# Graph layer and mixture of experts on one core: b3 is split once and added by a matmul, gate and silu are multiplied from PSUM

## What was changed

The load and broadcast of b3 for each tile is gone. b3 (8 x 768) is loaded whole, twice, to partitions 0 to 7 and 32 to 39; GpSimd scales it by 1024 and splits it into a high part (partitions 0 to 7) and a low part (32 to 39), ahead of the scatter of the last chunk. It also builds `pick_b3`, 64 x 1024, which for expert e has 16 in rows e and 32 + e of its 128 columns. In each third of a tile, TensorE runs one more matmul, of 64 rows and 256 columns, that adds the expert's scaled b3 row to g in PSUM; TensorE reads one more register from the table for it. VectorE multiplies silu(h) by g straight from PSUM, in two pieces, and the separate product over 768 columns is gone. The third row of the table holds 128 times the expert's number instead of the number.

```diff
-        b3_in = tu[:, free:free + 2 * UN * F].bitcast(F32).rearrange("p (s f) -> p s f", s=UN)
+        BL = 32
+        b3_raw = tu[:, free:free + 2 * F].bitcast(F32)
+        free += 2 * F
+        b3_parts = tu[0:2 * BL, free:free + F]
+        free += F
+        pick_b3 = tu[0:2 * BL, free:free + E * P]
...
# SyncE, after the loads of the expert weights
+            sp.wait_ge(sum_mm, 2 * KD * NC)
+            for at in (0, BL):
+                sp.dma_start(b3_raw[at:at + E, :], b3[:, :]).then_inc(b3_arrived, 16)
             sp.wait_ge(pad_built, 1)
...
-            def load_b3(t, s):
-                e = sp.value_load(table[:, 2, bass.ds(t, 1)], min_val=0, max_val=E - 1)
-                sp.dma_start(b3_in[:, s, :], b3[bass.ds(e, 1), :].rearrange("a f -> (a f)").partition_broadcast(P)
-                             ).then_inc(b3_arrived[s], 16)
...
                     load_tile(s, start_of(t + UN))
-                    load_b3(t + UN, s)
...
-            for t in range(UN):
-                load_b3(t, t)
# GpSimd
             nc.gpsimd.memset(pad[:, 0:D + 1], 0.0).then_inc(pad_built, 1)
+            nc.gpsimd.memset(b3_parts, 0.0)
+            step.wait_for(nc.gpsimd.memset(pick_b3, 0.0))
+            picks = pick_b3.rearrange("p (e w) -> p e w", e=E)
+            for at in (0, BL):
+                step.wait_for(nc.gpsimd.affine_select(out=picks, in_=picks, compare_op=ALU.not_equal, fill=S_ACT,
+                                                      base=-at, pattern=[[-1, E], [0, P]], channel_multiplier=1))
+            pool.wait_ge(b3_arrived, 32)
+            for at in (0, BL):
+                src = b3_raw[at:at + E, :]
+                step.wait_for(nc.gpsimd.tensor_scalar(src, src, S_W, None, ALU.mult))
+                ins = nc.gpsimd.tensor_copy(b3_parts[at:at + E, :], src)
+            step.wait_for(ins)
+            nc.gpsimd.tensor_tensor(b3_parts[BL:BL + E, :], b3_raw[BL:BL + E, :], b3_parts[BL:BL + E, :],
+                                    ALU.subtract).then_inc(b3_ready, 1)
+            pool.wait_ge(b3_ready, 1)
 
             scatter(NC - 1, False)
# TensorE
-                        pe.wait_ge(gated_ready, 2 * t + (i - 1))
+                        pe.wait_ge(act_ready, 2 * t + (i - 1))
...
+                    if k == 0:
+                        mm(psum[:, m, FP:2 * FP], pick_b3[:, bass.ds(pick, P)], b3_parts[:, m * FP:(m + 1) * FP],
+                           start=False, stop=False)
...
                 p = place_of(t)
+                pick = pe.value_load(table[:, 2, bass.ds(t, 1)], min_val=0, max_val=(E - 1) * P)
...
             pe.wait_ge(table_ready, 1)
+            pe.wait_ge(b3_ready, 1)
# VectorE
-            def gate_g(t, s, nth):
-
-                dve.wait_ge(b3_arrived[s], 16 * nth + 16)
+            def activate(t):
+                if not (isinstance(t, int) and t == 0):
+                    dve.wait_ge(fa_lo, t)
                 for i, (lo, hi) in enumerate(HG):
-
                     dve.wait_ge(silu_ready, 2 * t + (i + 1))
...
-            def activate(t):
-
-                dve.wait_ge(gated_ready, 2 * t + 2)
-                if not (isinstance(t, int) and t == 0):
-                    dve.wait_ge(fa_hi, t)
-                v.scalar_tensor_tensor(out=act_f, in0=gated, scalar=S_ACT, in1=silu_h,
-                                       op0=ALU.mult, op1=ALU.mult).then_inc(act_ready, 1)
+                    cols = slice(lo * FP, hi * FP)
+                    v.scalar_tensor_tensor(out=act_f[:, cols].rearrange("p (m w) -> p m w", w=FP),
+                                           in0=psum[:, lo:hi, FP:2 * FP], scalar=S_ACT / S_SUM,
+                                           in1=silu_h[:, cols].rearrange("p (m w) -> p m w", w=FP),
+                                           op0=ALU.mult, op1=ALU.mult).then_inc(act_ready, 1)
```

More of the change, by code:

```diff
@@ L236, in moe_gnn_kernel @@
         free = 2 * KD * N
-        b3_in = tu[:, free:free + 2 * UN * F].bitcast(F32).rearrange("p (s f) -> p s f", s=UN)
-        free += 2 * UN * F
+        BL = 32
[4 more added lines that the diff above has]
+        pick_b3 = tu[0:2 * BL, free:free + E * P]
+        free += E * P
         pad = tu[:, free:free + 2 * ROW].bitcast(F32)
         free += 2 * ROW
-        silu_h, gated, act_f = (rb[:, F * i:F * i + F] for i in range(3))
+        silu_h, act_f = (rb[:, F * i:F * i + F] for i in (0, 2))
         act_tr = [tu[:, 2 * F * i:2 * F * (i + 1)].rearrange("p (h f w) -> p h f w", h=2, f=KF) for i in range(UN)]
@@ L264, in moe_gnn_kernel @@
         xin_arrived = [sem(f"xin_arrived{s}") for s in range(UN)]
-        b3_arrived = [sem(f"b3_arrived{s}") for s in range(UN)]
+        b3_arrived, b3_ready = sem("b3_arrived"), sem("b3_ready")
         consts, zeroed, late_consts = sem("consts"), sem("zeroed"), sem("late_consts")
@@ L286, in moe_gnn_kernel @@
         act_moved = [sem(f"act_moved{s}") for s in range(UN)]
-        hg_mm, silu_ready, gated_ready, act_ready = sem("hg_mm"), sem("silu_ready"), sem("gated_ready"), sem("act_ready")
+        hg_mm, silu_ready, act_ready = sem("hg_mm"), sem("silu_ready"), sem("act_ready")
         fa_hi, fa_lo = sem("fa_hi"), sem("fa_lo")
@@ L728, in _, with hidden @@
             ranks(NC - 1)
-            def hidden(t, s, nth, place, m):
+            def hidden(t, s, nth, place, pick, m):
                 if m == 0:
@@ L772, in tile @@
                 p = place_of(t)
+                pick = pe.value_load(table[:, 2, bass.ds(t, 1)], min_val=0, max_val=(E - 1) * P)
                 for m in range(NP):
-                    hidden(t, s, nth, p, m)
+                    hidden(t, s, nth, p, pick, m)
                 if not isinstance(t, int) or t >= LATE:
@@ L941, in silu @@
                 if not (isinstance(t, int) and t == 0):
-                    act.wait_ge(act_ready, t)
+                    act.wait_ge(act_ready, 2 * t)
                 for i, (lo, hi) in enumerate(HG):
@@ L949, in act_high @@
             def act_high(t, s, nth):
-                act.wait_ge(act_ready, t + 1)
+                act.wait_ge(act_ready, 2 * t + 2)
                 if not isinstance(t, int):
@@ L1183, in _ @@
             v.tensor_scalar(tab_f[:, 1, :], experts_seen, float(EW), -float(EW), ALU.mult, ALU.add)
-            step.wait_for(v.tensor_scalar(tab_f[:, 2, :], experts_seen, -1.0, None, ALU.add))
+            step.wait_for(v.tensor_scalar(tab_f[:, 2, :], experts_seen, float(P), -float(P), ALU.mult, ALU.add))
             v.tensor_copy(table, tab_f).then_inc(table_ready, 1)
@@ L1222, in tile @@
             def tile(t, s, nth):
-                gate_g(t, s, nth)
                 activate(t)
```

## The program it belongs to

```python
def graph_conv(feats, adj, W, b):
    agg = adj @ feats
    return relu(concatenate([feats, agg], -1) @ W + b)
x = x + gnn(layernorm(x), adj, ...)                      # two graph_conv layers, x is 2048 x 256
def ffn(x, Wg, W1, W2, W3, b3):                          # 8 experts, F = 768, TOP_K = 2
    logits = einsum('bsd,de->bse', x, Wg)
    top_logits, top_idx = top_k(logits, 2)
    C = sum(one_hot(top_idx) * softmax(top_logits)[..., None], -2)
    h = einsum('bsd,edf->bsef', x, W1)
    g = einsum('bsd,edf->bsef', x, W3) + b3
    return einsum('bse,bsef,efd->bsd', C, silu(h) * g, W2)
x = x + ffn(layernorm(x)[None], ...)[0]
```

## Baseline

| what | before |
| --- | --- |
| PE, PEld, DVE, ACT, POOL busy, us | 511.6, 294.5, 300.5, 206.4, 138.5 |
| mean granted TensorE clock | 0.969 |
| L745 PE (hidden), 702 matmuls | 160.9 us busy |
| L760 PE (down), 702 matmuls | 83.1 us busy |
| L1196 DVE (g + b3), 78, in two shapes | 42.5 us busy, mean 555 ns |
| L1207 DVE (times silu), 39 | 37.3 us busy, mean 958 ns |
| L434 SyncE's DMA of b3, 39, 384.0 KB each | 4.0 us to landing |
| L488 POOL, tensor_scalar, 128x1024 f32 | 2771 ns |
| L489 POOL, cast, 128x1024 to f16 | 1036 ns |
| L490 POOL, subtraction, 128x1024 to f16 | 2131 ns |
| L409 SyncE's first store of the pad rows | issued at 285.95 us |
| L745 first matmul of the expert stage | 310.73 us |
| chain that ended last | SPq 35%, PE 35% |

### Its profile

How to read it: one execution, slowest core, us unless ns; L and a number is a source line. 1 busy time by engine, 2 the same in 40 slices (tenths; PEclk the granted TensorE clock), 3 DMA queues, 4 the chain that set the end, 5 groups by cost and what they waited for, 6 DMA issues and landing times.

```text
span 589.1 us, 10201 instructions
## 1 busy us (share of the span) xinstructions
PE 511.6 (87%) x2943; PEld 294.5 (50%) x2944; DVE 300.5 (51%) x601; ACT 206.4 (35%) x324; POOL 138.5 (24%) x111
## 2 busy tenths in 40 slices
PE   2999999999999999997538969999989899989960
PEld 2776665654654545443313545555545465545540
DVE  6765543440342685767753445555554464455530
ACT  4654443330230737465632323323322233222310
POOL 3600000000000152616360133223222322232231
PEclk9999999999999999999777999999999999999995
DMA  8508634000220675859475789888788879788855
GB/s 307 194 1 339 232 141 145 0 1 0 80 91 13 231 229 173 252 184 337 133 221 123 145 153 166 160 165 160 159 171 152 153 155 179 156 151 171 160 90 158
DMA packets 123641, 91.78 MB, mean 156 GB/s; under 512 B 91968, under 2 KB 111424, under 8 KB 121536
## 3 DMA queue, kind: packets, MB, share of 16 engines
q1 hardware_dynamic: 109280, 75.30, 49.3%
q0 software_dynamic: 7152, 9.34, 9.2%
q10 hardware_dynamic: 7184, 6.83, 3.8%
HBM read 58.38 MB, written 14.72 MB: 124 GB/s over the span
## 4 chain that ended last, share of the span: by engine, by line
SPq 35%; PE 35%; issue 8%; DMA 8%; POOL 7%; DVE 4%; ACT 1%; POOLq 0%; DVEq 0%; ACTq 0%
PE psum L624 21%; SPq L439 11%; SPq L416 9%; SPq L425 8%; POOL routed_rows L521 6%; PE psum L599 5%; PE psum L581 3%; SPq L433 3%; PE psum L614 3%; SPq L434 3%; SPq L429 2%; DMA routed_rows<-rb 2%; DMA row_sums<-rb,fixed 2%; DMA big<-in_L_gnn_W_dram 1%; PE psum L745 1%
## 5 line engine op out<-in xcount | busy, mean ns | idle before, releaser
L745 PE MATMUL psum<-big,gw 128*128 x702 | 160.9, 384 | 20.8 <-issue 14.0
L624 PE MATMUL psum<-big,tu 128*128 128x512 f16 (+1 forms) x768 | 178.4, 379 | 0.1
L545 POOL DMA_INDIRECT row_sums<-rb,fixed x39 | 73.8, 1891 | 198.2 <-DVE rb L1217 167.7
L745 PEld LDWEIGHTS psum<-big,gw 128*128 128x128 f16 x702 | 67.3, 99 | 104.2 <-issue 31.8
L624 PEld LDWEIGHTS psum<-big,tu 128*128 128x128 f16 x768 | 74.8, 98 | 75.5 <-DVE big L970 0.6
L760 PE MATMUL psum<-big,tu 128*128 x702 | 83.1, 273 | 9.7 <-DMA tu<-tu 4.9
L945 ACT ACTIVATE rb<-psum 128x512 f32<-128x512 f32 x78 | 38.2, 490 | 125.6 <-PE psum L745 125.6
L760 PEld LDWEIGHTS psum<-big,tu 128*128 128x128 f16 x702 | 67.5, 98 | 28.8 <-issue 16.4
L970 DVE SCALAR_TENSOR_TENSOR big<-psum,big 128x512 f16<-128x512 f32 (+1 forms) x64 | 44.0, 690 | 45.6 <-ACT big L793 45.6
L1196 DVE SCALAR_TENSOR_TENSOR rb<-psum,tu 128x512 f32<-128x512 f32 x78 | 42.5, 555 | 43.8 <-ACT rb L945 43.4
L1217 DVE TENSOR_SCALAR rb<-psum,fixed 128x256 f32<-128x256 f32 x39 | 18.8, 483 | 86.6 <-DMA fixed<-routed_rows 80.8
(11 more groups left out here) (119 smaller groups left out, 386.2 us busy)
## 6 DMA issues: line engine op xcount, KB each, us to landing
tu<-in_L_ffn_b_dram SPq DMA_DIRECT2D x39, 384.0 KB, 4.0
stage<-in_L_ffn_W_dram SPq DMA_DIRECT2D x26, 384.0 KB, 3.7
big<-in_adj_dram SPq DMA_DIRECT2D x8, 1024.0 KB, 4.9
rb<-in_adj_dram SPq DMA_DIRECT2D x8, 1024.0 KB, 6.3
tu<-in_L_ffn_W_dram SPq DMA_DIRECT2D x17, 384.0 KB, 4.3
big<-in_x_dram SPq DMA_DIRECT2D x4, 512.0 KB, 6.1
rb<-in_x_dram ACTq DMA_DIRECT2D x4, 512.0 KB, 3.9
row_sums<-rb ACTq DMA_DIRECT2D x4, 512.0 KB, 3.2
```

What stands on the lines that cost most here:

```text
L545: nc.gpsimd.indirect_dma_start(out=total, out_offset=bass.IndirectOffsetOnAxis(ap=token_ix[:, s, 1:2], axis=0), in_=y_out[:, s, :], in_off ...
L624: last = mm(psum[:, SUM[f], :], u[:, a, j, f * P:(f + 1) * P], adj_t[:, bass.ds(c, 1), b, j, :].rearrange("p a w -> p (a w)"), start=False ...
L745: last = mm(psum[:, m, :], xt_in[:, s, a, k, :], w, start=(n == 0), stop=(n == 3 * KD - 1))
```

## Forecast, written ahead of the run

SyncE's queue was taken to bound the expert stage, with TensorE the limit after the change. 590.9 - 9 (tiles) - 1.5 (tail) + 7.5 (late start) = about 588 us, likeliest 588.5, range 580 to 600.

## Timing with the edit

The edit cost 4.9% of the run time.

The changed kernel takes 619.55 us (617.14 to 620.59) against 590.45: the ratio is 1.049 (95% interval 1.045 to 1.053), so it is slower by 5%. Its profiled execution has a span of 617.5 us, 28.4 longer than before.

What follows compares the result with a forecast made beforehand.

Steps and rivals of the forecast that it cites:

- three new matmuls of a tile: TensorE, expert stage: b3's added matmuls of 256 columns, priced at 0.118 us each, 0.35 us a tile.
- What limited the kernel before: Expert stage: SyncE's queue never rests and sets the pace at 6.56 us a tile; TensorE without a gap needs 5.85.
- The second register read: TensorE, ahead of each tile: one more register read may show by 0.1 to 0.3 us.
- The late start: Ahead of the expert stage: GpSimd's split of b3 delays the last chunk's subtraction, copy and scatters; 7.5 us lost.
- a scatter's long wait: Last chunk's scatters: one took 6.03 us beside SyncE's pad stores, so part of the late start is won back.
- The tail: End of the kernel: it no longer starts late, about 1.5 us saved.
- The 38 tiles: Expert stage: a tile falls to 6.32 us, 0.24 saved each, 9 us in all.
- The prediction's way to the other side: Register read fully exposed on TensorE, tiles at 6.5 us, late start paid whole: about 598 us; no separate chance given.

## Afterwards

### Why the prediction was wrong

It forecast 588.5 us, most likely no change beyond 1%, with a range of 580 to 600; the kernel takes 619.55.

**The main cause: b3's matmul is 64 rows high, and its neighbours are 128.** The prediction priced the three new matmuls of a tile like any matmul of 256 columns, 0.118 us each and 0.35 us a tile, from rows in which all matmuls had 128 rows. That is the step that failed: without these matmuls a tile takes 6.12 us and with them 6.97, so they cost 0.85 us a tile. In the changed kernel one third of a tile takes 1.61 us; with b3's operands filled up to 128 rows by zeros, and nothing else changed, it takes 1.40 us, and the whole kernel 595.8 instead of 619.6 us (the kernel before took 587.3 and 590.5 us beside them). A second 64-row matmul right behind the first added only 0.11 us to a third. So each passage from 128 rows to 64 and back costs 0.21 us, beside the columns: 0.11 ahead of the 64-row matmul and 0.10 behind it. The trace shows it as weight loads, of the 64-row matmul and of the first one behind it, that start only with their own matmul, where with 128 rows they run ahead. It happens 3 x 39 = 117 times. The Trainium skill, "TensorEngine Tiling (Array Packing)", section "Key Properties", says: "Changing tiling mode (not just tile) drains the TensorE". The runs agree, as the trace names b3's matmul 64\*128 and its neighbours 128\*128, with 0.21 us for the way there and back; they don't show what is drained.

**What limited the kernel before: right, as far as it is shown.** The prediction said that SyncE's queue set the pace, since it never rested, and that TensorE could do a tile in 5.85 us. With the b3 loads taken out of the loop of the kernel before, a tile fell from 6.52 to 5.86 us and the time to 564.8 us (one run; the kernel before took 588.0 beside it). The queue then waited for VectorE, and TensorE ran without a gap. So removing the load was worth 0.66 us a tile, 25 us in all. The run takes away the issues on the queue and the transfers together (the DMA engines were 85% busy from 350 to 550 us before, and 69% from 350 to 530 us without the loads), so it does not tell which of the two held the tiles up. The change then spends more than was won on TensorE, which had become the limit:

| a tile, us | from | value |
| --- | --- | --- |
| kernel before | its trace | 6.52 |
| without b3's loads in the loop | kernel before, b3 loaded thrice | 5.86 |
| changed kernel without b3's matmuls | register read, new VectorE product | 6.12 (+0.26) |
| b3's matmuls with 128 rows | three times 256 columns | 6.41 (+0.29) |
| b3's matmuls with 64 rows | the changed kernel | 6.97 (+0.56) |

**The second register read: in the bounds given.** The prediction allowed 0.1 to 0.3 us and took 0.12; the step from 5.86 to 6.12 us holds the register read and the other VectorE product together. It lies ahead of a tile's first matmul: from the start of the `down` matmuls to that one it takes 2.28 us on average without b3's matmuls, and 1.97 us in the kernel before with b3 loaded for three tiles only. At one such gap VectorE's products had ended 1.3 us ahead of the matmul, and the profile shows nothing that TensorE waited for. That fits the read, but no run took it away alone, so it is argued and not shown.

**The late start: right in kind, too small.** The prediction said that the split of b3 on GpSimd would hold back the last chunk's subtraction, ScalarE's copy and the scatters, and took 7.5 us, in the hope that a scatter's long wait would shrink. The scatter started at 302.1 instead of 291.1 and the first tile at 321.5 instead of 310.7: 10.7 us. GpSimd stood idle for 8.0 us until b3's loads had landed, at 289.6, and then took 7.8 us for the split; both are as forecast. But the long scatter was still 5.05 us (6.03 before), so only 1 us was won back. With the split behind the scatters the first scatter came at 289.2, which shows the cause.

What that move gives the whole kernel depends on TensorE's clock. TensorE's wait for b3 stands ahead of 14 warming matmuls, which only keep its clock up. With the split late these ran right ahead of the first tile: it came at 319.6, at a granted clock of 1.00 instead of 0.50, and the first three tiles took 17.5 us instead of 20.3. That is 2.7 of the 5.6 us by which the span got shorter, and the earlier start 1.8. With the wait put behind the warming matmuls, and b3's matmul with 128 rows, the first tile came at 316.8 but at 0.50 again, and the first three tiles took 18.2 us. By an estimate from these rows (17.5 us less nine passages of 0.21), with the wait left in its place three tiles with 128 rows would take 15.7 us and end at 335.3; they ended at 335.0. So that edit won almost nothing. The kernel with it took 593.2 us, and its first tile is still 6 us later than in the kernel before.

**The tail: wrong, and small.** 1.5 us were to be won; from the start of the last tile to the end it took 31.3 us instead of 30.8.

The sum: forecast +7.5 - 9 - 1.5 = -3 us; measured +10.7 + 17.1 + 0.5 = +28.3 us of a span that grew by 28.4. The 38 tiles were forecast at -9 and came to +17.1, a miss of 26 us, of which 0.56 x 38 = 21 are the change of height. The rest is made of the step to 6.12 us, 0.26 instead of 0.12 us a tile (+5), b3's matmuls with 128 rows, 0.29 instead of 0.35 (-2), and the tile before, 6.56 us by the prediction's rows and 6.52 by the starts of the tiles (+1.5). The prediction's way to the other side (the read fully exposed, the late start paid whole: 598 us) came true in both parts and left the height out; with 128 rows the kernel took 595.8.

Even without the change of height the change would not have paid: with 128 rows and the late split it is 0.9% (0.6 to 1.2%) slower than the kernel before. In the profiled executions a tile gains only 6.52 - 6.42 = 0.10 us, 4 us in all, the start loses 6, and the end gains 0.7, which makes 1.6 us. The medians are 5.2 us apart (593.2 and 588.0); the profiled execution of the kernel before was a slower one of its kind (590.9 us), so the rows do not divide the other 3.6 us.

### What to carry to other kernels

When work moves from a queue that is saturated to an engine that is nearly so, price it on the new limit at its real shape: a matmul with fewer rows than its neighbours is not paid by its columns alone, and zeros up to 128 rows may be cheaper than the short form. Look for what else a one-time preparation stands ahead of in an in-order engine. Look also at the time between warming work and the real work: here 6.5 us of idle time between them went with 2.7 us more in the first three tiles. A test that simply takes the load away (here 564.8 us) shows what the removal is worth before anything is built in its place.

### What the runs showed of the hardware

- From 128 rows to 64 and back costs TensorE 0.21 us in a full stream of matmuls, 0.11 on the way there and 0.10 on the way back; the second of two 64-row matmuls in a row costs 0.11 us for its 256 columns.
- The weight load of the 64-row matmul is not pulled ahead: 0.42 us idle before it, and it starts with its matmul. With 128 rows it starts 0.21 us ahead.
- After 6.5 us without matmuls the granted clock of TensorE was 0.50 in the next 4.5 us of matmuls, the level of 1.2 GHz; without the idle time it was 1.00, the level of 2.4 GHz.
- GpSimd's multiplication of 8 x 768 elements took 2.14 us. By an estimate from the 2.77 us for 128 x 1024 in the kernel before, 768 columns on all partitions would take 2.08. Sixteen times fewer partitions saved nothing.
